# Windowed attention kernel: each projection as one f32 product of the loaded x, with K and O taken out of their banks by VectorE

**Trace summary.** One profiled execution on the slowest core, in us unless ns is written; L12 is line 12 of the kernel. 1 busy time (PEld: TensorE's weight loads), 2 busy tenths in 40 slices (PEclk: granted clock), 3 DMA queues, 4 the chain that ended last, 5 costly groups with the idle time before them and its releaser, 6 DMA issues.

```text
span 855.9 us, 43193 instructions; the slowest of 8 cores (847.3 to 855.9 us)
## 1 busy us (share of the span) xinstructions
PE 727.2 (85%) x16600; PEld 598.2 (70%) x16600; DVE 709.2 (83%) x3304; ACT 699.7 (82%) x2658; POOL 636.5 (74%) x1706
## 2 busy tenths in 40 slices
PE   0000079999999899999999999999999999999996
PEld 0000067888878788888888788788888888888875
DVE  5677968888888788888888888788888888888884
ACT  0000018899899799999999999999999999999995
POOL 6150015766778688888988888888888888888883
PEclk9999999999999999999999999999999999999999
DMA  8999955224323232333233323332333233223101
GB/s 257 321 330 333 322 155 165 57 60 116 105 51 108 86 101 56 102 101 100 56 102 103 101 57 101 92 101 52 105 102 90 65 105 102 53 53 92 30 17 51
DMA packets 44588, 97.45 MB, mean 114 GB/s; under 512 B 10208, under 2 KB 29152, under 8 KB 41312
## 3 DMA queue, kind: packets, MB, share of 16 engines
q1 hardware_dynamic: 42528, 94.54, 37.6%
q10 hardware_dynamic: 1856, 0.15, 0.2%
HBM read 52.18 MB, written 8.39 MB: 71 GB/s over the span
## 4 chain that ended last, share of the span: by engine, by line
PE 80%; issue 9%; DMA 3%; ACT 2%; ACTq 2%; POOL 2%; DVE 1%; POOLq 0%; DVEq 0%
PE s_bank L399 19%; PE t_bank L419 17%; PE o_bank L447 15%; PE kq_bank L349 12%; PE th_bank L419 6%; PE v_bank L374 6%; PE y_bank L459 5%; ACTq L501 2%; DMA bias_raw<-pce_d 2%; ACT probs L543 1%; POOL bias_all L610 1%; DMA bias_raw<-bias_raw 1%; ACT pt_sb L551 1%; DVE probs L752 0%; DVE o_parts L772 0%
## 5 line engine op out<-in xcount | busy, mean ns | idle before, releaser
L649 POOL TENSOR_SCALAR probs<-probs,inv_sum 128x144 f32<-128x144 f32 x1024 | 374.7, 385 | 95.1 <-DVE inv_sum L761 95.1
L543 ACT ACTIVATE probs<-probs,minus_max 128x144 f32<-128x144 f32 x1024 | 410.0, 408 | 0.5 <-DVE minus_max L752 0.4
L752 DVE CUSTOM_DVE_ANT_0 probs<-s_bank,bias_all 128x144 f32<-128x144 f32 x1024 | 253.2, 302 | 69.1 <-PE s_bank L399 66.5
L638 POOL TENSOR_TENSOR q_diag<-q_all,head_mask 128x128 f32<-128x128 f32 x512 | 200.8, 423 | 22.7 <-ACT q_all L532 22.7
L419 PE MATMUL t_bank<-ident,probs 128*128 128x128 f32 x1024 | 209.9, 287 | 5.9 <-DVE pt_sb L768 2.5
L543 ACT ACTIVATION_READ_ACCUMULATOR probs<-probs,minus_max 128x1 f32 x1024 | 199.0, 194 | 0.0
L399 PE MATMUL s_bank<-k_all,q_diag 64*32 64x144 f32 x8192 | 187.2, 289 | 7.1 <-issue 3.1
L768 DVE COPY pt_sb<-t_bank 128x512 f32<-128x512 f32 x256 | 174.9, 683 | 3.2 <-PE t_bank L419 3.2
L419 PEld LDWEIGHTS t_bank<-ident,probs 128*128 128x128 f32 x1024 | 115.8, 141 | 64.4 <-issue 48.7
L551 ACT ACTIVATE pt_sb<-th_bank 64x512 f32<-64x512 f32 x256 | 151.0, 590 | 10.0 <-PE t_bank L419 8.3
L399 PEld LDWEIGHTS s_bank<-k_all,q_diag 64*32 64x32 f32 x8192 | 110.4, 106 | 51.0 <-issue 29.6
(11 more groups left out here) (57 smaller groups left out, 691.3 us busy)
## 6 DMA issues: line engine op xcount, KB each, us to landing
k_all<-x_image_d SPq DMA_DIRECT2D x64, 512.0 KB, 11.4
v_all<-v_stage SPq DMA_DIRECT2D x288, 64.0 KB, 2.1
v_all<-v_all SPq DMA_DIRECT2D x98, 128.0 KB, 2.5
x_band<-x_d SPq DMA_DIRECT2D x9, 1024.0 KB, 5.8
y_strip<-x_own_d SPq DMA_DIRECT2D x8, 1024.0 KB, 6.3
out_d<-y_strip SPq DMA_DIRECT2D x7, 1024.0 KB, 5.1
v_all<-v_all SPq DMA_DIRECT2D x14, 160.0 KB, 2.7
out_d<-y_strip SPq DMA_DIRECT2D x1, 768.0 KB, 3.9
```

What stands on the lines that cost most here:

```text
L543: nc.scalar.activation(w, w, ACT.Exp, bias=minus_max[:, J % 2, n:n + 1], scale=-1.0, accum_out=row_sum[:, J % 2, n:n + 1]).then_inc(exp_do ...
L638: ins = nc.gpsimd.tensor_tensor(q_diag[:, J % 2, g, r].rearrange("p i (h q) -> p h i q", h=2), q.unsqueeze(1).to_broadcast([PARTS, 2, 4, QB]),
L649: nc.gpsimd.tensor_scalar(w, w, inv_sum[:, J % 2, n:n + 1], 1.0, ALU.mult, ALU.mult).then_inc(normed, 1)
L752: nc.vector.tensor_tensor_reduce(out=window(J % 2, i, r), in0=s_bank[r][:, WIN_KEYS * (i % 2):WIN_KEYS * (i % 2 + 1)].rearrange("p (c k) - ...
```

**Starting point.**

| | us |
|---|---|
| median of 3 runs | 858.67 (855.85 to 919.23) |
| the profiled execution | 857.73 |
| span of its slowest core (2) | 855.9; the eight 847.3 to 855.9 |
| granted TensorE clock of the cores | 0.994 to 1.000 |
| busy: PE / DVE / ACT / POOL | 727.2 / 709.2 / 699.7 / 636.5 |

**Reference program.**

```python
x = x + attention(group_norm(x))            # x: (2, 128, 256, 256) f32, 32 groups of 4 channels
# attention over blocks of 4x4 pixels, 8 heads of 32:
proj = xt @ w_in.T + b_in                   # 128 -> 3 * 256 (q, k, v)
# keys and values of a block: its own and the 8 blocks around it, 144 keys
scores = einsum('bhvnqd,bhvnkd->bhvnqk', q, k) / sqrt(32) - (bias + cut)
out = einsum('bhvnqk,bhvnkd->bhvnqd', softmax(scores), v)
out = out @ w_out.T + b_out                 # 256 -> 128
```

**Patch.** 1/sigma is multiplied once into the three parts of w_in. Each projection is one f32 product of x as loaded, without the three fp32r products; the output projection likewise with O and w_out in f32. x has three band buffers in place of two, and band 2 is loaded at step 4. K is taken out of its bank with its bias by VectorE, in the middle of a step; O is copied once, by VectorE. VectorE's two passes over each piece of x and its subtraction for O are gone, and so is GpSimd's splitting of the weights.

```diff
-                if b >= 2:
-                    sp.wait_ge(xh_split, at(piece_number(b - 2, PIECES - 1) + 1))
-                sp.dma_start(x_band[:, b % 2], x[:, b]).then_inc(x_loaded[b % 2], 16)
+                if b >= X_BANDS:
+                    last = piece_number(b - X_BANDS, PIECES - 1)
+                    sp.wait_ge(v_made, at(last + 1))
+                    sp.wait_ge(q_made, at(last + 1))
+                sp.dma_start(x_band[:, b % X_BANDS], x[:, b]).then_inc(x_loaded[b % X_BANDS], 16)
...
-                if J == QUADS - 5:
+                if J == 4:
                     load_band(2)
...
             def project(bank, n, c0):
-                for m, (x_part, w_part) in enumerate(PRODUCTS):
-                    mm = nc.tensor.matmul(bank, w_parts[:, w_part, c0:c0 + PARTS], xh_parts[:, n % 2, x_part],
-                                          start=m == 0, stop=m == len(PRODUCTS) - 1)
-                return mm
+                b, k = band_and_piece(n)
+                return nc.tensor.matmul(bank, w_scaled[:, c0:c0 + PARTS], x_band[:, b % X_BANDS, k], start=True, stop=True)
...
             def project_v(n):
...
                 for half in range(2):
-                    for m, (x_part, w_part) in enumerate(PRODUCTS):
-                        mm = nc.tensor.matmul(
-                            v_bank[:, half * HD:(half + 1) * HD],
-                            xh_parts[:, n % 2, x_part, half * PARTS:(half + 1) * PARTS],
-                            w_parts[:, w_part, 2 * HD:], start=m == 0, stop=m == len(PRODUCTS) - 1)
+                    mm = nc.tensor.matmul(v_bank[:, half * HD:(half + 1) * HD],
+                                          x_band[:, b % X_BANDS, k, half * PARTS:(half + 1) * PARTS],
+                                          w_scaled[:, 2 * HD:], start=True, stop=True)
...
             def project_out(J):
...
-                for m, (o_part, w_part) in enumerate(PRODUCTS):
-                    for g in range(HG):
-                        mm = nc.tensor.matmul(y_bank[:, 0:PAIR_TOKENS], w_out_parts[:, w_part, g], o_parts[:, o_part, g],
-                                              start=m == 0 and g == 0, stop=m == len(PRODUCTS) - 1 and g == HG - 1)
+                for g in range(HG):
+                    mm = nc.tensor.matmul(y_bank[:, 0:PAIR_TOKENS], w_out[:, g], o_sb[:, g], start=g == 0, stop=g == HG - 1)
...
@@ ScalarE
             for J in range(STEPS):
-                if J % 2 == 0 and J >= 4:
-                    keep_o(J // 2 - 2)
                 for i in range(4):
...
-                    if i == 1 and J in PIECE_AT:
-                        keep_k(PIECE_AT[J])
...
@@ GpSimd
+            pool.wait_ge(rstd_ready, 1)
+            for c0, scaled in ((0, q_scaled), (2 * HD, v_scaled)):
+                nc.gpsimd.tensor_scalar(w_scaled[:, c0:c0 + HD], w_in[:, c0:c0 + HD], norm[:, 1:2], 1.0,
+                                        ALU.mult, ALU.mult).then_inc(scaled, 1)
...
@@ VectorE
+            nc.vector.tensor_scalar(w_scaled[:, HD:2 * HD], w_in[:, HD:2 * HD], norm[:, 1:2], None, ALU.mult).then_inc(k_scaled, 1)
...
+            def keep_k(n):
...
+                for g in range(HG):
+                    ins = nc.vector.tensor_scalar(
+                        k_all[:, g, 1 + k * PIECE_CB:1 + (k + 1) * PIECE_CB, row0:row0 + BAND_B, :].rearrange("p c b k -> p c (b k)"),
+                        kq_bank[:, g * PIECE_TOKENS:(g + 1) * PIECE_TOKENS].rearrange("p (c k) -> p c k", k=CB_KEYS),
+                        b_all[:, HG + g:HG + g + 1], None, ALU.add)
+                ins.then_inc(k_ready, 1)
...
                 if J % 2 == 0 and J >= 4:
-                    split_o(J // 2 - 2)
+                    keep_o(J // 2 - 2)
                 if 0 <= J - 1 < ALL_QUADS:
                     keep_pt(J - 1, 0)
...
                 if J in PIECE_AT:
+                    keep_k(PIECE_AT[J])
                     keep_v(PIECE_AT[J])
...
-                if J + 1 in PIECE_AT:
-                    round_x(PIECE_AT[J + 1])
-                    split_x(PIECE_AT[J + 1])
```

More of the change, by code:

```diff
@@ L71 @@
 EARLY = 2
+X_BANDS = 3
 def build(nc, x_image, x, x_own, w_in_t, b_in_c, w_out_t, b_out_c, pce, ident_d, group_avg_d, head_mask_d, edge_d, out):
     f32 = mybir.dt.float32
-    f32r = mybir.dt.float32r
     ACT = mybir.ActivationFunctionType
@@ L88, in sem @@
             return ctx.enter_context(nc.semaphore(name))
-        w_parts = sb("w_parts", [PARTS, 2, 3 * HD], f32r)
-        w_out_parts = sb("w_out_parts", [PARTS, 2, HG, CH], f32r)
+        w_scaled = sb("w_scaled", [PARTS, 3 * HD])
+        w_out = sb("w_out", [PARTS, HG, CH])
         b_in = sb("b_in", [PARTS, 3 * HG])
@@ L110, in build @@
         bias_all = sb("bias_all", [PARTS, 2, 2, 3, WB, WB, QB])
-        x_band = sb("x_band", [PARTS, 2, PIECES, PIECE_TOKENS])
+        x_band = sb("x_band", [PARTS, X_BANDS, PIECES, PIECE_TOKENS])
         y_strip = sb("y_strip", [PARTS, 2, PAIRS, PAIR_TOKENS])
-        xh_parts = sb("xh_parts", [PARTS, 2, 2, PIECE_TOKENS], f32r)
         k_all = sb("k_all", [PARTS, HG, KCB, KB, QB])
@@ L125, in build @@
         w_in = raw_weights[:, 0:3 * HD]
-        w_out = raw_weights[:, 3 * HD:3 * HD + HG * CH].rearrange("p (g c) -> p g c", g=HG)
         stat_in = k_all[:].rearrange("p g c b k -> p (g c b k)")[:, 0:STAT_BUFS * STAT_ROWS * WIDTH].rearrange(
@@ L143, in build @@
         pt_sb = sb("pt_sb", [PARTS, 2 * PT_OWN + PT_SHARED, 2, HEADS, QB])
-        o_parts = sb("o_parts", [PARTS, 2, HG, PAIR_TOKENS], f32r)
+        o_sb = sb("o_sb", [PARTS, HG, PAIR_TOKENS])
         kq_bank, v_bank, o_bank, y_bank = pb("kq_bank"), pb("v_bank"), pb("o_bank"), pb("y_bank")
@@ L158, in build @@
         cleared_pool = sem("cleared_pool")
-        x_loaded, y_loaded = [[sem(f"{name}{b}") for b in range(2)] for name in ("x_loaded", "y_loaded")]
+        x_loaded = [sem(f"x_loaded{b}") for b in range(X_BANDS)]
+        y_loaded = [sem(f"y_loaded{b}") for b in range(2)]
         y_stored = sem("y_stored")
-        xh_rounded, xh_split = sem("xh_rounded"), sem("xh_split")
+        q_scaled, k_scaled, v_scaled = sem("q_scaled"), sem("k_scaled"), sem("v_scaled")
         k_made, k_shifted, k_ready = sem("k_made"), sem("k_shifted"), sem("k_ready")
@@ L168, in build @@
         t_made, pt_act, pt_dve = sem("t_made"), sem("pt_act"), sem("pt_dve")
-        o_made, o_ready, o_split, y_made, y_ready = sem("o_made"), sem("o_ready"), sem("o_split"), sem("y_made"), sem("y_ready")
+        o_made, o_ready, y_made, y_ready = sem("o_made"), sem("o_ready"), sem("y_made"), sem("y_ready")
         N_CONST = 8
@@ L279, in shift_v @@
                                  v_all[to + CB_KEYS:to + 2 * CB_KEYS, tiles]).then_inc(v_shifted, 16)
-            consts = ((w_in, w_in_t), (w_out, w_out_t), (b_in[:], b_in_c), (b_out[:], b_out_c),
+            consts = ((w_in, w_in_t), (w_out[:], w_out_t), (b_in[:], b_in_c), (b_out[:], b_out_c),
                       (ident[:], ident_d), (group_avg[:], group_avg_d), (head_mask[:], head_mask_d), (edge_block[:], edge_d))
@@ L342, in _ @@
             mm.then_inc(mean_seen, 1)
-            PRODUCTS = ((0, 0), (0, 1), (1, 0))
             def project(bank, n, c0):
-                for m, (x_part, w_part) in enumerate(PRODUCTS):
-                    mm = nc.tensor.matmul(bank, w_parts[:, w_part, c0:c0 + PARTS], xh_parts[:, n % 2, x_part],
-                                          start=m == 0, stop=m == len(PRODUCTS) - 1)
-                return mm
+                b, k = band_and_piece(n)
+                return nc.tensor.matmul(bank, w_scaled[:, c0:c0 + PARTS], x_band[:, b % X_BANDS, k], start=True, stop=True)
             def project_k(n):
-                pe.wait_ge(xh_split, at(n + 1))
+                b, k = band_and_piece(n)
+                if n == 0:
+                    pe.wait_ge(k_scaled, 1)
+                pe.wait_ge(x_loaded[b % X_BANDS], at(16 * (b // X_BANDS + 1)))
                 pe.wait_ge(k_ready, at(n))
@@ L362, in project_q @@
             def project_q(n):
+                if n == 0:
+                    pe.wait_ge(q_scaled, 1)
                 pe.wait_ge(k_ready if n >= AHEAD else q_biased, at(n + 1 if n >= AHEAD else n))
@@ L369, in project_v @@
             def project_v(n):
+                b, k = band_and_piece(n)
+                if n == 0:
+                    pe.wait_ge(v_scaled, 1)
                 pe.wait_ge(v_ready, at(n))
                 for half in range(2):
-                    for m, (x_part, w_part) in enumerate(PRODUCTS):
-                        mm = nc.tensor.matmul(
-                            v_bank[:, half * HD:(half + 1) * HD],
-                            xh_parts[:, n % 2, x_part, half * PARTS:(half + 1) * PARTS],
-                            w_parts[:, w_part, 2 * HD:], start=m == 0, stop=m == len(PRODUCTS) - 1)
+                    mm = nc.tensor.matmul(v_bank[:, half * HD:(half + 1) * HD],
```

(48 more changed lines are left out.)

**Estimate beforehand.** The prediction took TensorE to bound the kernel: some 11 to 45 us more for the f32 groups, less 6 to 10 given back, expected as +23 us. It forecast 882 us, range 862 to 900.

**Outcome.**

| | before | after |
|---|---|---|
| median us | 857.39 (855.85 to 919.23) | 889.69 (888.63 to 891.14) |
| profiled execution | 857.73 | 889.23 |
| span of the slowest core (2 in both) | 855.9 | 887.4 |
| core 4, clock 1.000 in both | 847.3 | 883.8 |
| busy us: PE / DVE / ACT / POOL | 727.2 / 709.2 / 699.7 / 636.5 | 760.9 / 700.2 / 627.3 / 625.6 |

What follows compares the result with a forecast made beforehand.

Steps and rivals of the forecast that it cites:

- TensorE is the pacer and ScalarE only nearly tied: Where the change acts: TensorE 98 to 100% busy from 190 us on; ScalarE idles for its transposes, so relieving it gives little.
- the 4.6 us that the prediction leaned on: ScalarE's idle time waiting for TensorE's transposes, 200 to 400 us before the change; taken as a sign that TensorE paces.
- fewer instructions are not less work: K, Q, V and output projections: four f32 instructions replace six fp32r, at 0.21 to 0.23 us each, 0.85 to 0.93 a group.
- The price of the old group: Six fp32r matmuls of a projection taken as 0.81 us start to start; over 280 groups, 11 to 34 us more on TensorE.
- The give-back of 6 to 10 us: Time returned on TensorE: its waits for other engines shrink by 5 to 8 us, the ramp by 1 or 2.
- an earlier start: The ramp at the kernel's beginning shrinks by 1 or 2 us, as x needs no rounding first.
- K's bank emptied late, behind VectorE's reciprocals, so that Q has to wait: K's bank is emptied in VectorE's order and Q waits for it; claimed that it can cost a little, no size given.

**Why the prediction was right on the direction and short on the size.**

The main cause: TensorE sets the pace of the kernel, before and after. A projection group is the set of TensorE instructions that makes K, Q or V of one piece of x, or the output of one pair of quads; in f32 it takes 0.86 us where three fp32r products (fp32r is the rounded f32 type of the old parts) took 0.72. With 72 x 3 + 64 = 280 groups, and 0.147 us each by the steady pace (two steps of the pipeline went from 10.73 to 11.32 us and hold four groups), that is 41 us. With the f32 product alone put into the old kernel, it took 895.51 us against 854.96, 40.6 us more. The whole change took it from 857.39 to 889.69, 32.3 us more, so about 9 us came back elsewhere.

- **That TensorE is the pacer and ScalarE only nearly tied: right.** ScalarE's row looked as full as TensorE's, but TensorE waited for the others only 0.2 us in 540 (from 260 to 800 us of core 4), and stood 1.7 more for nothing that the profile names. ScalarE's own waits hardly tell the two apart: in those 540 us it waited 1.4 for TensorE, and the 4.6 us that the prediction leaned on lie in a stretch of another core in which TensorE itself had stood for 2.7. The runs do tell. With one of ScalarE's two probability copies left out of the kernel before, its busy time fell by 51.5 us in the same 540 and the pace did not move (10.73 us for two steps; 852.30 us in all, ratio 0.9963). With K and O off ScalarE, the x passes off VectorE and three fp32r products kept, the pace was 10.72 and the time 853.71 us against 854.96.
- **That fewer instructions are not less work: right.** Six fp32r instructions became four f32 ones, at 0.215 us each in place of 0.12. The prediction took 0.85 to 0.93 us a group from the slope over columns of the other f32 matmuls (0.81 to 0.91 ns a column; 4 x 256 columns at that slope are 0.83 to 0.93); 0.86 was measured. The Trainium skill says in "FP8 and Floating Point Precision", TensorE Precision Notes, that true FP32 takes four passes through the array. The trace agrees: each f32 matmul is two instructions, and one of them takes 0.215 us at 256 columns, twice what 256 columns take at the 2.4 GHz that the granted clock of 1.00 stands for.
- **The price of the old group: the step that failed.** The prediction took 0.81 us from the timeline's starts for six fp32r matmuls, and with it 0.04 to 0.12 us more a group, 11 to 34 us. The 0.81 us holds a part of the neighbours: with six fp32r matmuls a group's first start stands 0.14 us behind the start of the last pair of transposes, with four f32 instructions 0.22 us. The chain of waits of the old kernel has 0.72 for the same group. The difference of the two forms is 0.14 to 0.15 us. The prediction said that it could be more if the 0.81 held part of its neighbours, and put +23 us where +32 came.
- **The give-back of 6 to 10 us: right in size, not in its source.** It was to come from TensorE's waits for other engines and from an earlier start. The waits for other engines, from 125 us to the end, went from 9.8 to 9.0 us on core 2, the slowest, and from 10.1 to 8.1 on core 4. No earlier start shows: over the eight cores the first output projection starts at 163.7 us on average after the change, and at 161.6 with the f32 product alone. What shrank is short holds of TensorE that the profile ascribes to no engine, and what follows them. By how much 51 steady pairs of steps exceed 51 medians is 2.8 to 9.2 us over the eight cores before, 4.0 to 8.0 with the f32 product alone, and at most 1.2 after. On core 2 alone it went from 9.2 to 0.8 us. In the kernel before, that core stood for 2.71 us in one piece near 283 us and then ran at a granted clock of 0.52 from 285.6 to 288.4. The prediction read TensorE as 98 to 100% busy from 190 us on; on this core that holds from 300 to 800 us, and from 190 to 300 it was 96% at a granted clock of 0.98. Another 0.9 us against the f32 product alone lies in the last steps; that the output copy is one operation there instead of two would explain it, but was not tried by itself. What makes and ends the holds stays open: between kernels of one pace the excess on core 4 differs by up to 7 us (3.5 before and 10.1 with three fp32r products in the relieved kernel), so relief of ScalarE and VectorE alone does not remove them.
- **K's bank emptied late, behind VectorE's reciprocals, so that Q has to wait: no cost.** From 260 to 800 us of core 4 TensorE waited for nothing after the change. With the K and O copies put back on ScalarE the kernel took 890.53 us, ratio 1.0406 (1.0377 to 1.0434), no different from 1.0384 (1.0354 to 1.0415).

**What to carry to other kernels.**

When two engines look equally full, ask which one waits for the other, and price a change by the one that doesn't wait; work taken off the second is worth little until the first is shorter (0.4% here for a tenth of ScalarE's work). Price matmul forms by time a group, not by their count: here one f32 product costs 0.86 us where three fp32r products cost 0.72. Take the old and the new price from the same view, best from pieces of the chain of waits or from the period of the loop, since starts on the timeline can lend part of one group to its neighbour. Compare all cores before a few us are given a cause: one hold on the slowest core of the kernel before was worth 4 us.

**What the runs showed of the hardware.**

- An f32 matmul of 128x128 by 256 columns takes 0.43 us, as two instructions of 0.215 us (0.86 us for two matmuls); an fp32r one 0.12 us (0.72 us for six), both at a granted clock of 1.00. An f32 product is thus 3.6 times an fp32r one, and three fp32r products are 16% cheaper than one in f32.
- The Trainium skill gives in "TensorE: Matmul & The Clock Gate", Back-to-back issue gap, N/2.4 + 2.5 ns for a matmul by itself. An estimate from it for 256 columns is 109 ns, and 0.66 us for six; the runs show 0.72, and the measurement decides. With the two passes of an f32 instruction taken as 512 columns, the same formula gives an estimate of 0.86 us for four, which the trace agrees with. Why an fp32r matmul takes 11 ns more than the formula was not tried.
- VectorE took K out of PSUM with a bias a row nearly as fast as ScalarE: 471 ns against 462 ns for 128x256.
- After a hold of 2.71 us in the kernel before, the granted clock fell to its lower level: 0.93 from 284 to 286 us, 0.50 (1.2 of 2.4 GHz) from 286 to 288. A group of six fp32r matmuls took 1.33 us there, start to start, in place of 0.79, and the hold and the lower clock together cost that core 4.0 us.
- The steady period repeats within 0.02 us in most pairs, and its median is the same within 0.01 us in kernels of one form of the product, so a change of pace can be read from a single trace, where the time of a run also contains the short holds (0.4 to 10.1 us on core 4 here).
